# Attention and mixture-of-experts kernel: a new order of work across attention bodies, and one norm for the latents

**Profiler page.** The page is one execution under the profiler, slowest core; times in us unless marked ns, Lnnn a source line. Parts: engine busy times, 40 slices in busy tenths (PEclk is TensorE's granted clock), DMA queues, the critical chain, the costliest instruction groups (busy, mean ns, idle before and its releaser), DMA issues.

```text
span 373.6 us, 7220 instructions
## 1 busy us (share of the span) xinstructions
PE 284.3 (76%) x1677; PEld 222.9 (60%) x1678; DVE 247.9 (66%) x852; ACT 155.4 (42%) x360; POOL 177.7 (48%) x246
## 2 busy tenths in 40 slices
PE   0747979889889799897997984039998989898400
PEld 0425656667667576665675763028897978787400
DVE  5367677987888878888586443617776757576213
ACT  0323636545475454754463341104453535454200
POOL 4169342638667387474664516611343434344312
PEclk9966999999999999999698695559999999999855
DMA  6604402205013040030210100011121211211074
GB/s 152 190 1 113 132 1 71 62 0 149 11 41 117 0 149 9 18 104 0 80 43 0 31 1 21 22 44 33 47 56 44 59 50 49 53 46 40 8 206 131
DMA packets 24021, 22.26 MB, mean 60 GB/s; under 512 B 7354, under 2 KB 20532, under 8 KB 24000
## 3 DMA queue, kind: packets, MB, share of 16 engines
q1 hardware_dynamic: 21344, 16.72, 16.6%
q0 software_dynamic: 2656, 5.30, 4.6%
HBM read 15.66 MB, written 6.80 MB: 60 GB/s over the span
## 4 chain that ended last, share of the span: by engine, by line
PE 62%; DVE 12%; issue 11%; POOL 5%; DMA 4%; ACT 2%; SPq 1%; DVEq 1%; POOLq 0%; ACTq 0%
PE O_ps L1200 9%; PE S_ps L1178 9%; PE O_ps L1330 6%; PE S_ps L1311 6%; PE M L1151 4%; PE M L1157 3%; PE S_ps L1179 3%; PE Ta L1187 3%; PE Ta L1311 3%; PE Tb L1191 2%; PE Tb L1311 2%; PE O_ps L1331 2%; PE M L1320 2%; DMA kvq<-results 2%; POOL rms L499 2%
## 5 line engine op out<-in xcount | busy, mean ns | idle before, releaser
L576 POOL DMA_INDIRECT results<-kvq x39 | 38.3, 983 | 73.5 <-DVE kvq L952 73.5
L1007 ACT ACTIVATE prob<-sm,negmax 128x768 f32<-128x768 f32 x32 | 30.0, 937 | 72.6 <-DVE negmax L682 68.4
L1200 PEld LDWEIGHTS O_ps<-kvq,pT 128*128 128x128 f32 x384 | 49.5, 205 | 10.5 <-issue 8.4
L1200 PE MATMUL O_ps<-kvq,pT 128*128 128x64 f32 x384 | 52.2, 290 | 3.5 <-DVE o_sb L699 2.2
L682 DVE CUSTOM_DVE_ANT_0 sm<-S_ps,mbias,nrq 128x768 f32<-128x768 f32 x32 | 32.4, 1014 | 23.2 <-PE S_ps L1179 16.5
L484 POOL DMA_INDIRECT sorted_rows<-rows_out,pos x32 | 33.1, 1034 | 14.5 <-issue 7.2
L1106 ACT ACTIVATE pT<-S_ps 128x342 f32<-128x342 f32 x39 | 17.8, 457 | 52.5 <-PE Ta L1311 36.9
L1178 PE MATMUL S_ps<-kT,qT 64*128 64x512 f32 x64 | 38.0, 675 | 0.9 <-DVE kT L652 0.9
L1330 PE MATMUL O_ps<-w_parts,hT_hi 115*128 x117 | 33.1, 352 | 4.1 <-DVE kvq L952 2.8
L499 POOL TENSOR_TENSOR rms<-ssf,neghalf 128x8 f32<-128x8 f32 x16 | 27.2, 1697 | 1.3
L1330 PEld LDWEIGHTS O_ps<-w_parts,hT_hi 115*128 115x128 f32 x117 | 22.1, 189 | 9.3 <-issue 8.3
(11 more groups left out here) (183 smaller groups left out, 729.2 us busy)
## 6 DMA issues: line engine op xcount, KB each, us to landing
w_in<-in_w SPq DMA_DIRECT2D x8, 342.0 KB
w_last<-in_w_last SPq DMA_DIRECT2D x8, 342.0 KB
kvq<-sorted_rows SPq DMA_DIRECT2D x39, 65.0 KB, 1.9
cs<-in_ctx SPq DMA_DIRECT2D x8, 192.0 KB, 4.4
w_in<-in_w SPq DMA_DIRECT2D x8, 172.5 KB
kvq<-results SPq DMA_DIRECT2D x2, 640.0 KB, 5.1
sorted_rows<-pad_row POOLq DMA_DIRECT2D x8, 130.0 KB, 4.4
xs<-in_x SPq DMA_DIRECT2D x8, 128.0 KB, 3.6
```

Of the source, the lines that this page charges most:

```text
L576: nc.gpsimd.indirect_dma_start(out=results[:, :], out_offset=bass.IndirectOffsetOnAxis(ap=xt[q].bitcast(U32)[:, D + 1:ROW], axis=0), in_=y ...
L1007: nc.scalar.activation(prob[q][:], sm[q][:], ACT.Exp, bias=negmax[:, q:q + 1], scale=-1.0, accum_out=den[:, q:q + 1]).then_inc(prob_ready, 1)
L1200: ins = nc.tensor.matmul(O_ps[:, 0:DH], pT[q][:, j * P:(j + 1) * P], kvq[par(b)][:, j, D + h * DH:D + (h + 1) * DH], start=(j == 0), stop= ...
```

**Old kernel.**

| | before |
|---|---|
| time, median of 3 runs | 372.48 us (372.27 to 372.56) |
| the profiled execution: its own time, its span | 375.47 us, 373.6 us |
| TensorE matmul busy | 284.3 us, 76% |
| VectorE busy | 247.9 us, 66% |
| GpSimd busy | 177.7 us, 48% |
| ScalarE busy | 155.4 us, 42% |
| mean granted TensorE clock | 0.889 |
| share of the chain that ended last | TensorE 62%, VectorE 12%, issue 11%, GpSimd 5% |

**Computes.**

```python
# attention, for each of 8 batches: x (256, 128), ctx (512, 96)
lat = layernorm(x)                                   # (x - m) / sqrt(v + 1e-5)
ln = (lat - mean(lat)) * rsqrt(var(lat) + 1e-5) * g_l + b_l
xn = (ctx - mean(ctx)) * rsqrt(var(ctx) + 1e-5) * g_x + b_x
q = ln @ Wq.T
k, v = split(concat([xn @ Wkv.T, ln @ Wlkv.T], axis=1))   # 768 keys, 2 heads of 64
attn = softmax(where(mask, rmsnorm(q) / 8 @ rmsnorm(k).T, -max))
x = x + (attn @ v) @ Wo.T + bo
# experts: 8, of which 2 for each row, by the largest distance to the centroids
xs = layernorm(x)
w, sel = top_k(sqrt(max(|xs|^2 + |c|^2 - 2 xs @ c.T, 1e-12)), 2)
w = softmax(w)
x = x + sum over the two experts of w * ((silu(xs @ Wg + bg) * (xs @ W1 + b1)) @ W2 + b2)
```

**Change tried.**

- The latents get one norm in place of two: with `v` the variance of a row of `x`, `rstd` is `(v * (1 + eps) + eps * eps) ** -0.5`, which is the product of both; `xhat`, its statistics and its `rstd2` go.
- Preparation steps 0 to 3 of a batch move from the body before it to the end of the body two before it. Steps 4 to 7 stay one body ahead, in another order.
- The copy of step 5 (`kvq` rows 2 and 3) moves from VectorE to ScalarE.
- Each unit's product has its own 64 columns of `O_ps`. The reciprocals of the sums and the scaling of the outputs are done for both heads of a tile at once, twice a body in place of four times.
- The first scores of the next body stand ahead of the last product of this one, and other steps change places in all four queues.
- In the setup, the eight stores of filler rows (`pad_row`) stand ahead of the norms of the keys on GpSimd. Bodies 5 and 6 are written out behind a loop of two turns in place of three, and body 6 prepares no ninth batch.

```diff
-            pool_rstd(p, n, var[:], rstd[:], mv, stat1_done, rstd1_done)
-
-        def pool_rstd2(p, n):
-            pool_rstd(p, n, var2[:], rstd2[:], mv2, stat2_done, rstd2_done)
+
+            held(p, (stat1_done, lin(n, 2, 2)))
+            nc.gpsimd.tensor_scalar(var[:, 0:CT], mv[:, 0:CT, 1], LN_EPS, None, ALU.add).then_inc(rstd1_done, 1)
+            nc.gpsimd.tensor_scalar(var[:, CT:], mv[:, CT:, 1], 1.0 + LN_EPS, LN_EPS * LN_EPS, ALU.mult, ALU.add).then_inc(rstd1_done, 1)
+            p.wait_ge(rstd1_done, lin(n, 3, 2))
+            nc.gpsimd.tensor_tensor(rstd[:], var[:], neghalf[:, 0:CT + QT], ALU.pow).then_inc(rstd1_done, 1)
...
         def pool_body(p, b, first=False, last=False, ahead=True):
             n, m, f = after(b, 1), after(b, -1), after(b, 2)
+            if not last:
+                pool_rms(p, n, 0)
             if ahead:
                 pool_rstd1(p, f)
-            if not first:
-                pool_rstd3(p, m)
-            if not last:
-                pool_rms(p, n, 0)
+            if not last:
                 pool_rms(p, n, 1)
-            if ahead:
-                pool_rstd2(p, f)
             if ahead:
                 pool_xb(p, f)
             if not first:
+                pool_rstd3(p, m)
                 pool_router(p, m)
                 pool_weights(p, m)
             if last:
@@ -544,26 +536,26 @@
                 ins = nc.gpsimd.memset(mbias[q][:, M:NK], 0.0)
...
             pool_rstd1(p, 0)
-            pool_rstd2(p, 0)
             p.wait_ge(zeroed, 2)
             p.wait_ge(ld_const, LOADED)
             pool_xb(p, 0)
-            pool_rms(p, 0, 0)
-            pool_rms(p, 0, 1)
-            pool_rstd1(p, 1)
-            pool_rstd2(p, 1)
-            pool_xb(p, 1)
-
             region_v = sorted_rows[0:E * REGION, :].rearrange("(e r) c -> r e c", r=REGION)
             spare_v = sorted_rows[E * REGION:, :].rearrange("(j p) c -> p j c", p=P)
             for j in range(E // 2):
                 for rows in (region_v[0:P, 2 * j:2 * j + 2, :], spare_v[:, 2 * j:2 * j + 2, :]):
                     p.dma_start(rows, pad_row[:].unsqueeze(1).to_broadcast([P, 2, ROW])).then_inc(scattered[j % 2], 16)
 
+            pool_rms(p, 0, 0)
+            pool_rms(p, 0, 1)
+            pool_rstd1(p, 1)
+            pool_xb(p, 1)
+
             pool_body(p, 0, first=True)
-            with p.Fori(0, 3) as i:
+            with p.Fori(0, 2) as i:
                 pool_body(p, (i, 1, 2))
                 pool_body(p, (i, 2, 2))
+            pool_body(p, 5)
+            pool_body(p, 6, ahead=False)
...
-        def dve_stats2(v, n):
-            v.wait_ge(norm1_done, lin(n, 2, 1))
-            wait(v, xz_done, lin(n, 1, 0))
-            for t in range(QT):
-                ins = nc.vector.bn_stats(stat2[:, t, :], xhat[:, t, :])
-            ins.then_inc(stat2_done, 1)
-            held(v, (stat2_done, lin(n, 2, 1)))
-            for t in range(QT):
-                ins = nc.vector.bn_aggr(mv2[:, t, :], stat2[:, t, :])
-            ins.then_inc(stat2_done, 1)
-
-        def dve_xhat(v, n):
+        def dve_cn(v, n):
 
             q = par(n)
-            v.wait_ge(rstd1_done, lin(n, 2, 2))
-            wait(v, xz_done, lin(n, 1, 0))
-            for t in range(QT):
-                ins = nc.vector.tensor_scalar(xhat[:, t, :], xs[q][:, t, :], mv[:, CT + t, 0:1],
-                                              rstd[:, CT + t:CT + t + 1], ALU.subtract, ALU.mult)
-            ins.then_inc(norm1_done, 1)
-
-        def dve_cn(v, n):
-
-            q = par(n)
+            v.wait_ge(rstd1_done, lin(n, 3, 3))
             wait(v, prep_pe, lin(n, 8, 2 - 16))
             for t in range(CT):
                 ins = nc.vector.tensor_scalar(cn[:, q, t, :], cs[q][:, t, :], mv[:, t, 0:1],
                                               rstd[:, t:t + 1], ALU.subtract, ALU.mult)
-            ins.then_inc(norm1_done, 1)
+            ins.then_inc(cn_done, 1)
 
         def dve_xz(v, n):
 
             q = par(n)
-            v.wait_ge(rstd2_done, lin(n, 2, 2))
+            v.wait_ge(rstd1_done, lin(n, 3, 3))
             wait(v, prep_pe, lin(n, 8, 1 - 16))
             for t in range(QT):
-                ins = nc.vector.tensor_scalar(xz[:, q, t, :], xhat[:, t, :], mv2[:, t, 0:1],
-                                              rstd2[:, t:t + 1], ALU.subtract, ALU.mult)
+                ins = nc.vector.tensor_scalar(xz[:, q, t, :], xs[q][:, t, :], mv[:, CT + t, 0:1],
+                                              rstd[:, CT + t:CT + t + 1], ALU.subtract, ALU.mult)
             ins.then_inc(xz_done, 1)
 
...
-        def dve_den(v, b, u):
-
-            v.wait_ge(prob_ready, lin(b, UNITS, u + 1))
-            q = u % 2
-            nc.vector.reciprocal(rden[:, q:q + 1], den[:, q:q + 1]).then_inc(rden_done, 1)
-
-        def dve_o(v, b, u):
-            q, (t, h) = u % 2, divmod(u, H)
-            v.wait_ge(rden_done, lin(b, UNITS, u + 1))
-            v.wait_ge(pv_done, lin(b, UNITS, u + 1))
-            if u == 0:
+        def dve_den(v, b, t):
+
+            v.wait_ge(prob_ready, lin(b, UNITS, H * t + H))
+            nc.vector.reciprocal(rden[:, H * t:H * t + H], den[:, H * t:H * t + H]).then_inc(rden_done, 1)
+
+        def dve_o(v, b, t):
+            v.wait_ge(rden_done, lin(b, QT, t + 1))
+            v.wait_ge(pv_done, lin(b, UNITS, H * t + H))
+            if t == 0:
                 wait(v, post_pe, lin(b, 5, 1 - 5))
-            nc.vector.tensor_scalar(o_sb[:, t, h * DH:(h + 1) * DH], O_ps[:, 0:DH], rden[:, q:q + 1], None,
-                                    ALU.mult).then_inc(o_ready, 1)
+            nc.vector.tensor_tensor(o_sb[:, t, :].rearrange("p (h d) -> p h d", h=H),
+                                    O_ps[:, t * D:(t + 1) * D].rearrange("p (h d) -> p h d", h=H),
+                                    rden[:, H * t:H * t + H].unsqueeze(2).to_broadcast([P, H, DH]), ALU.mult).then_inc(o_ready, 1)
 
...
         def dve_body(v, b, first=False, last=False, ahead=True):
             n, m, f = after(b, 1), after(b, -1), after(b, 2)
             if not last:
-                dve_prep(v, n, 1)
+                dve_prep(v, n, 3)
             if ahead:
                 dve_stats(v, f)
             dve_max(v, b, 1)
+            if not last:
+                dve_ss(v, n, 0)
+            dve_split(v, b)
+            if not last:
+                dve_keys(v, n, 0)
+            if ahead:
+                dve_xz(v, f)
+            if not last:
+                dve_ss(v, n, 1)
+            dve_max(v, b, 2)
+            if ahead:
+                dve_cn(v, f)
             dve_den(v, b, 0)
             dve_o(v, b, 0)
-            dve_split(v, b)
-            if not last:
-                dve_prep(v, n, 3)
             if not first:
                 dve_x2(v, m)
-            dve_max(v, b, 2)
-            if not last:
-                dve_ss(v, n, 0)
+            if not last:
+                dve_keys(v, n, 1)
+            dve_max(v, b, 3)
             if not first:
                 dve_xf(v, m)
             if not last:
-                dve_prep(v, n, 5)
-            dve_den(v, b, 1)
-            if ahead:
-                dve_xhat(v, f)
-            dve_o(v, b, 1)
-            if not last:
-                dve_ss(v, n, 1)
-                dve_keys(v, n, 0)
-            dve_max(v, b, 3)
-            if ahead:
-                dve_stats2(v, f)
-            dve_den(v, b, 2)
-            if not last:
-                dve_keys(v, n, 1)
-            if ahead:
-                dve_cn(v, f)
-            dve_o(v, b, 2)
-            if not last:
                 dve_prep(v, n, 7)
+                dve_centre(v, n)
             if not first:
                 dve_top(v, m)
-            if ahead:
-                dve_xz(v, f)
             if not last:
                 dve_max(v, n, 0)
-                dve_centre(v, n)
-            dve_den(v, b, 3)
-            dve_o(v, b, 3)
+            dve_den(v, b, 1)
+            dve_o(v, b, 1)
             if not first:
                 dve_place(v, m)
+            if ahead:
+                dve_prep(v, f, 1)
 
...
             dve_stats(v, 0)
-            dve_xhat(v, 0)
-            dve_stats2(v, 0)
+            dve_xz(v, 0)
             dve_cn(v, 0)
-            dve_xz(v, 0)
...
             dve_prep(v, 0, 7)
-            dve_xhat(v, 1)
-            dve_stats2(v, 1)
+            dve_xz(v, 1)
             dve_cn(v, 1)
             dve_max(v, 0, 0)
-            dve_xz(v, 1)
             dve_centre(v, 0)
+            dve_prep(v, 1, 1)
             dve_body(v, 0, first=True)
-            with v.Fori(0, 3) as i:
+            with v.Fori(0, 2) as i:
                 dve_body(v, (i, 1, 2))
                 dve_body(v, (i, 2, 2))
+            dve_body(v, 5)
+            dve_body(v, 6, ahead=False)
...
+            if step == 5:
+                nc.scalar.copy(kvq[q][:, 2:4, 0:2 * D], M1[:].rearrange("p (t n) -> p t n", t=2)).then_inc(m1_out, 1)
+                return
...
```

(133 more changed lines are left out.)

**Forecast.** The prediction took TensorE to set the pace in the attention bodies, with idle time largely behind VectorE and GpSimd. It summed 372.5 - 9.5 (seven bodies) - 1.5 (setup) = 361.5 us, range 355 to 368.

**Outcome.** Change in run time: +9.4%.

| | before | after |
|---|---|---|
| time, median | 372.52 us (372.27 to 375.35) | 408.01 us (407.76 to 409.07) |
| ratio to before | | 1.094, 95% interval 1.088 to 1.100 |
| the profiled execution: its own time, its span | 375.47 us, 373.6 us | 408.14 us, 406.3 us |
| TensorE matmul busy | 284.3 us | 307.5 us |
| VectorE busy | 247.9 us | 226.2 us |

The change made the kernel 9% slower. VectorE lost 22 us of work, and TensorE, with the same matmuls, is busy 23 us longer.

The account below looks back on a forecast made before the run.

Parts of the forecast that it names:

- TensorE's idle time is all that can be won, 2.2 to 2.6 us a body.: In the attention bodies all matmuls stay, so only TensorE's idle time can be won: about 17 us over seven bodies.
- VectorE loses about 2.5 us of 20.2 a body.: In each body VectorE drops the first latent norm, its statistics, the `kvq` copy and about half the output scaling: 2.5 us.
- Therefore 1.2 to 1.5 us come off each of seven bodies, 9.5 us in all.: In the attention bodies, shorter waits behind VectorE and GpSimd were to save 1.2 to 1.5 us each, 9.5 us over seven.
- TensorE will wait at the body's end, where four preparation steps need ScalarE's `lnT`.: At a body's end, TensorE waits for `lnT`, which ScalarE makes behind the next exponential, itself behind VectorE's routing; no size given.
- The setup gives 1.5 us.: In the setup, the chain drops `xhat`, its statistics and the second `rstd`: at most 2.5 us, of which 1.5 counted.
- The way to end slower: a wait of 1 us in each body, 378 us.: In-order queues, with preparation behind exponential and routing, add 1 us to each of seven bodies: about 378 us; slower had 0.07.

**Why the prediction was wrong.**

The prediction was 361.5 us, 11 us faster; the kernel takes 408.0 us, 35.5 us slower. The main cause is the new order of VectorE's queue, and in it above all the place of one instruction. The change puts the third unit's masked maximum behind a key norm and a latent norm that wait for GpSimd, which is busy with the last batch's scatters: the maximum starts 4.8 us after its scores are there, TensorE stands still for 4.1 to 4.5 us in each settled body, and then works 9.2 us at half clock. That instruction moved back alone gave 391.2 us, 16.8 of the 35.5 us; what is left there are waits of up to 1.2 us for VectorE's other work, with the clock still falling. With VectorE's order alone put right (the maxima of the third and fourth unit ahead of the key norms, the latent and context norms behind both) the kernel takes 371.8 us, 0.997 of the kernel before (0.990 to 1.004). With the wait left in and filled with 34 useless transposes it takes 383.9 us, and the clock stays at 1.00 in its first five stretches from one output projection to the next. So of the 36 us between the changed kernel and the one with VectorE's order put right, 24.1 us came back with the clock, and 12 us are the wait and the rest.

Point by point:

- *TensorE's idle time is all that can be won, 2.2 to 2.6 us a body.* Right as a bound, and half of the account: nothing in it bounds what can be lost. A body went from 24.0 to 30.6 us with the same matmuls. The idle time did lie behind VectorE, but mostly not where the prediction put it: of TensorE's waits before, between 60 and 220 us, 10.2 us stood ahead of the transposes of the last batch's outputs, held by the routing on VectorE, and only 1.9 us ahead of products that waited for output scaling.
- *VectorE loses about 2.5 us of 20.2 a body.* Nearly right: it is busy 18.07 to 18.24 us after, 2.0 to 2.1 less.
- *Therefore 1.2 to 1.5 us come off each of seven bodies, 9.5 us in all.* This is the step that failed. It went from less work on VectorE to a shorter body and never followed VectorE's new queue to see what its maxima wait for. With the third unit's scores ready, VectorE still waited 1.0 and 2.25 us for GpSimd ahead of their maximum, 3.3 us, more than the 2.0 to 2.1 us of work that it lost, and the norms themselves came on top. The scores lay ready from 97.3 to 102.16 us while the instructions ahead of their maximum waited or ran. The Trainium skill ("TensorE: Matmul & The Clock Gate", "Architectural detail: the array is 16× 32×32, not 1× 128×128") calls VectorE's queue a strict first-in, first-out one; the trace agrees. And the gain is not there without the wait either: with VectorE's order put right a body at full clock takes 24.1 us, with VectorE busy 17.95 us in it. The 10.2 us of waits for the routing are gone there, but 5.3 us ahead of scores, 3.0 us for ScalarE's `lnT` and 2.6 us for key norms stand in their place.
- *TensorE will wait at the body's end, where four preparation steps need ScalarE's `lnT`.* The wait is there, 0.71 us; it was the smaller of the two places.
- *The setup gives 1.5 us.* The first matmul starts 2.5 us earlier (8.36 us against 10.90), which was the bound given, but the first scores only 1.2 us earlier (25.70 against 26.90): the eight stores of filler rows, now ahead of the key norms, hold GpSimd for 6.07 us up to 18.1 us, and the first key norm starts there. The first transposes of body 0 then start later, at 34.15 us against 32.98: four preparation steps of batch 1 now stand ahead of them where two stood. So at that point the kernel is 1.2 us later, with two preparation steps more behind it.
- *The way to end slower: a wait of 1 us in each body, 378 us.* The direction and the kind (in-order queues) were right. It was sized at 1 us without a row for it, put in the wrong place, and had no term for the clock. One moved line, the third maximum ahead of both norms, gave 391.2 us; there a body at full clock took 23.48 us and one with the same idle time (1.94 us against 2.07) in which the clock fell took 29.16 us.

The other part of the cause is GpSimd. With its scatters moved one body later, and VectorE's order as changed, the one stretch from output projection to output projection without scatters took 22.88 us at full clock, 1.2 us less than the same stretch before (24.07). That is about the gain that the prediction hoped for, in one stretch of one run and with less work on GpSimd. In the other bodies the scatters then held up the routing norm by up to 4.1 us, and the kernel took 404.3 us in one run. And with only the key norm moved ahead of the third maximum in the kernel before, its first bodies took 30.3 and 31.5 us and the whole 442.1 us in one run.

Behind the 4.5 us wait the granted clock was 0.50 for 9.2 us, and with the wait filled it was 1.00 throughout the first five bodies. The Trainium skill ("TensorE: Matmul & The Clock Gate", "What's actually happening") has the array at 1.2 GHz by default, and says that activity releases it; the traces agree. What they do not settle is why the clock falls in some bodies with 2 us of scattered idle time and not in others.

**What to carry to other kernels.**

When a change reorders queues, follow for each instruction on the main loop what stands ahead of it in its own queue, and what those wait for; a norm of a batch that is needed much later should not stand ahead of the maximum that TensorE needs next. Put the results of the slow engine (here GpSimd, behind four scatters) last in the fast engine's queue, and count a wait of several us on TensorE twice (here 4.5 us, and about 4.6 us lost to the half clock behind it). A wait can be told from its clock by filling it with work that nobody uses.

**What the runs showed of the hardware.**

- Work added to TensorE made the kernel 24.1 us faster: 34 transposes (3.88 us) in a wait kept the granted clock at 1.00 in the first five bodies, and a body fell from 30.6 to 26.4 us.
- A clock that fell cost 5.7 us in a body with 1.9 us of idle time (29.16 us against 23.48 us).
